# Last column of slots 0 to 3 moved between the tiles of slot 3, its weights loaded on their own

**Profile.** One profiled execution on the slowest core, in us unless ns is written; L12 is line 12 of the kernel. 1 busy time (PEld: TensorE's weight loads), 2 busy tenths in 40 slices (PEclk: granted clock), 3 DMA queues, 4 the chain that ended last, 5 costly groups with the idle time before them and its releaser, 6 DMA issues.

```text
span 163.9 us, 2088 instructions
## 1 busy us (share of the span) xinstructions
PE 159.3 (97%) x785; PEld 125.7 (77%) x785; DVE 141.5 (86%) x161; ACT 122.5 (75%) x80; POOL 1.7 (1%) x9
## 2 busy tenths in 40 slices
PE   8899999899999999999999999999999999999993
PEld 2578768688888886888888888788888888788871
DVE  0464797899996599999999999999999999977782
ACT  3139399699989999999999999929997986401110
POOL 4000000000000000000000000000000000000000
PEclk9999999999999999999999999999999999999999
DMA  4999999999999996899999762999999900000000
GB/s 166 353 414 414 419 399 418 422 415 399 428 424 420 412 419 189 358 430 424 420 424 420 302 230 68 384 356 332 410 318 352 386 10 0 2 0 4 4 0 1
DMA packets 8667, 48.12 MB, mean 294 GB/s; under 512 B 968, under 2 KB 1232, under 8 KB 4176
## 3 DMA queue, kind: packets, MB, share of 16 engines
q1 hardware_dynamic: 8648, 47.97, 73.7%
q10 hardware_dynamic: 8, 0.00, 0.0%
HBM read 47.97 MB, written 0.00 MB: 293 GB/s over the span
## 4 chain that ended last, share of the span: by engine, by line
PE 88%; DMA 8%; DVE 1%; SPq 1%; issue 0%
PE bank L691 84%; DMA raw<-x 4%; DMA raw<-x_first 3%; PE bank L365 2%; DVE x_cast L545 1%; PE bank L705 1%; PE bank L374 0%; PE bank L349 0%; DVE x_cast L589 0%; SPq L413 0%; PE bank L356 0%; SPq L415 0%; SPq L416 0%; PE bank L381 0%; PE bank L385 0%
## 5 line engine op out<-in xcount | busy, mean ns | idle before, releaser
L691 PE MATMUL bank<-x_cast,w_hi 128*128 128x512 f32 x320 | 101.7, 394 | 1.3 <-DVE x_cast L589 0.7
L691 PE MATMUL bank<-x_cast,w_lo 128*128 128x512 f32 x320 | 100.7, 391 | 0.0
L557 DVE SCALAR_TENSOR_TENSOR psq_acc<-raw,con,psq_acc 128x1024 f32<-128x1024 f32 x64 | 78.2, 1285 | 0.2 <-DMA raw<-x 0.2
L481 ACT ACTIVATE low_bits<-raw 128x4096 uint8<-128x4096 uint16 x20 | 72.4, 3619 | 4.1 <-DMA raw<-x 4.0
L691 PEld LDWEIGHTS bank<-x_cast,w_hi 128*128 128x128 f32 x320 | 59.7, 189 | 16.8 <-issue 3.5
L691 PEld LDWEIGHTS bank<-x_cast,w_lo 128*128 128x128 f32 x320 | 60.3, 189 | 12.8
L488 ACT CAST x_cast<-raw 128x2048 fp32r<-128x2048 f32 x19 | 36.3, 1910 | 6.8 <-PE bank L691 3.7
L545 DVE CAST x_cast<-raw 128x2048 fp32r<-128x2048 f32 x16 | 19.6, 1227 | 1.1 <-DMA raw<-x 1.1
L589 DVE CAST x_cast<-raw 128x1024 fp32r<-128x1024 f32 (+1 forms) x12 | 7.1, 602 | 8.1 <-DMA raw<-x_first 4.2
L537 DVE TENSOR_TENSOR w_lo<-raw,w_hi 128x1024 fp32r<-128x1024 f32 x8 | 9.8, 1223 | 4.6 <-ACT w_hi L472 4.6
L272 ACT ACTIVATE black<-bank,con 128x256 f32<-128x256 f32 (+1 forms) x6 | 3.3, 545 | 12.6 <-PE bank L691 12.6
(11 more groups left out here) (51 smaller groups left out, 29.6 us busy)
## 6 DMA issues: line engine op xcount, KB each, us to landing
raw<-x SPq DMA_DIRECT2D x35, 1024.0 KB, 8.0
raw<-x_first SPq DMA_DIRECT2D x9, 512.0 KB, 8.5
raw<-w SPq DMA_DIRECT2D x8, 512.0 KB, 9.6
raw<-w_pairs SPq DMA_DIRECT2D x3, 256.0 KB, 7.3
side<-stm SPq DMA_DIRECT2D x1, 512.0 KB, 12.2
raw<-slab SPq DMA_DIRECT2D x1, 384.0 KB, 3.0
raw<-x_block SPq DMA_DIRECT2D x1, 256.0 KB, 3.5
con<-consts SPq DMA_DIRECT2D x1, 249.0 KB, 8.7
```

The source lines that it names most:

```text
L481: nc.scalar.activation(low_bits[:, :, :], words.rearrange("p k (n h) -> p k n h", h=2)[:, :, :, 0], ACT.Copy, accum_out=low_sums[:, pair:p ...
L557: done = nc.vector.scalar_tensor_tensor(acc, x_raw[:, s % RING, kk], weight, acc, ALU.mult, ALU.add)
L691: return nc.tensor.matmul(bank[:, acc_bank(s // PER, m, b), :], (w_hi, w_lo)[part][:, tile_place(k), m * P:(m + 1) * P], x_cast[:, s % CAS ...
```

**Timings so far.**

| what | before |
|---|---|
| median of 3 runs | 165.62 us (165.45 to 166.11) |
| profiled execution, its own time | 165.72 us |
| span of that execution | 163.9 us |
| TensorE busy | 159.3 us (97%) |
| VectorE busy | 141.5 us (86%) |
| ScalarE busy | 122.5 us (75%) |
| TensorE's granted clock, mean | 0.998 |
| DMA rate in the slices from 8.2 to 28.7 us | 414, 414, 419, 399, 418 GB/s |
| idle time of TensorE that an engine or a load ended, in total | 2.5 us in four waits: 0.8, 0.7, 0.6 and 0.4 us |

**Reference program.**

```python
wp = wfts @ ft_w.T + ft_b                      # 1024 x 257
bp = bfts @ ft_w.T + ft_b
w, wpsqt = wp[:, :256], wp[:, 256:]
b, bpsqt = bp[:, :256], bp[:, 256:]
acc = stm * concatenate([w, b], axis=1) + (1.0 - stm) * concatenate([b, w], axis=1)
x = crelu(acc)                                 # clip to 0..1
x = crelu(x @ l1_w.T + l1_b)
x = crelu(x @ l2_w.T + l2_b)
x = x @ l3_w.T + l3_b
return x + (wpsqt + bpsqt) * (stm - 0.5)
```

**Patch.** The products of the last column for slots 0 to 3 now stand between the two tiles of slot 3 and no longer ahead of slot 4; those of slots 12 and 13 stay at the start of slot 15. Their weight column is now a tensor of its own (128 x 40, 20 KB), whose load ScalarE issues first of all; its three parts are made after the cast of tile 4 and no longer after tile 6. The other constants, 128 x 458, are loaded with the sides ahead of slot 16 (before: constants after tile 5, sides ahead of slot 10), and the bias of the last column is doubled at slot 20. The black part and the mix of phase 0 stand at slots 26 and 30. The loads of the first ten tiles read one packed tensor, in the same sizes and order. The branch for inputs with low bits (not taken with these inputs) goes by slots and not by chunks, and is three branches on TensorE instead of one.

```diff
-PE_PAIRS = {4: (0, 2), 15: (12,)}
+PE_PAIRS = {3 * KS + 1: (0, 2), 15 * KS: (12,)}
...
-ACT_BLACK = (23, 24)
-DVE_MIX = (23, 24)
+ACT_BLACK = (26, 30)
+DVE_MIX = (26, 30)
...
+LATE_LOADS = 16
...
             def load_first(t):
-                sp.dma_start(x_raw[:, t // KS, t % KS], x_first[t - 1]).then_inc(x_first_landed[t - 1], 16)
+                sp.dma_start(x_raw[:, t // KS, t % KS], head_part(head, f"x{t}")).then_inc(x_first_landed[t - 1], 16)
...
             load_first(5)
-            sp.dma_start(con[:, :], consts).then_inc(con_landed, 16)
             load_first(6)
...
-                if s == PER // 2:
+                if s == LATE_LOADS:
+                    sp.dma_start(con[:, 0:C_WP], consts).then_inc(con_landed, 16)
                     sp.dma_start(side[:, :], stm.partition_broadcast(P)).then_inc(side_landed, 16)
                 load_slot(s)
...
+            act.dma_start(con[:, C_WP:C_ALL], wp).then_inc(wp_landed, 16)
             for part in range(4):
                 first_hi_part(part)
...
-                dve.wait_ge(con_landed, 16)
+                dve.wait_ge(wp_landed, 16)
                 dve.wait_ge(psq_w_zeroed, 1)
...
-                if t == 3 * KS:
+                if t == 2 * KS:
                     set_up_psq()
...
                 if s == PER:
                     dve.wait_ge(side_landed, 16)
                     dve.wait_ge(psq_added, KS * psq_before(s))
+                    dve.wait_ge(con_landed, 16)
+                    nc.vector.tensor_scalar(psq_bias[:, :], con[:, C_BP:C_BP + 1], 2.0, None,
+                                            ALU.mult).then_inc(psq_bias_ready, 1)
...
             for s in range(2, BODY):
-                if s in PE_PAIRS:
-                    pe.wait_ge(psq_w_ready, 1)
-                    for first in PE_PAIRS[s]:
-                        psq_products(first)
...
                 for kk in range(KS):
+                    if KS * s + kk in PE_PAIRS:
+                        pe.wait_ge(psq_w_ready, 1)
+                        for first in PE_PAIRS[KS * s + kk]:
+                            psq_products(first)
...
                         with pe.If(general == 1):
-                            pe_general(pe)
+                            pe_general_phase(pe, 0)
+                        with pe.If(general == 1):
+                            pe_general_layers(pe)
+                        with pe.If(general == 1):
+                            pe_general_phase(pe, 1)
+                            pe.wait_ge(hidden1_ready[2], 1)
+                            pe.wait_ge(g_cast_zeroed, SPREAD)
```

More of the change, by code:

```diff
@@ L59 @@
                slice(2 * KC - KS, 2 * KC), slice(KC, 2 * KC - KS))
+HEAD_ROWS = ([("slab", HALF + COLS), ("block", COLS), ("w1", HALF), ("x1", WIDE), ("w2", KS * HALF), ("x2", WIDE),
+              ("x3", WIDE), ("w3", KS * HALF), ("x4", WIDE), ("w4", KS * HALF)]
+             + [(f"x{t}", WIDE) for t in range(KC + 1, FIRST * KS)])
+HEAD_WORDS = P * sum(words for _, words in HEAD_ROWS)
 ACT_CAST = {s for s in range(FIRST, SLOTS) if s % 2 == 1} | {24}
-PE_PAIRS = {4: (0, 2), 15: (12,)}
+PE_PAIRS = {3 * KS + 1: (0, 2), 15 * KS: (12,)}
 PE_PSQ = {s + h for firsts in PE_PAIRS.values() for s in firsts for h in range(2)}
@@ L93, with head_part @@
 C_ALL = C_WP + KT
+def head_part(head, name):
+    at = 0
+    for other, words in HEAD_ROWS:
+        if other == name:
+            return head[at:at + P * words].rearrange("(p n) -> p n", p=P)
+        at += P * words
 def casts_before(s, scalar):
@@ L117, with build @@
 PAIRS = pairs_until(SLOTS)
-def build(nc, slab, x_block, x_first, w_one, w_pairs, x, w, consts, stm, out):
+def build(nc, head, wp, x, w, w_slots, consts, stm, out):
     with ExitStack() as ctx:
@@ L140, in build @@
         psq_bias = sb("psq_bias", [P, 1], F32)
-        psq_slow = sb("psq_slow", [P, KC], F32)
+        psq_slow = sb("psq_slow", [P, KS], F32)
         ones = sb("ones", [P, P], F32)
@@ L187, in build @@
         con_landed = sem("con_landed")
+        wp_landed = sem("wp_landed")
         side_landed = sem("side_landed")
@@ L232, in build @@
         g_psq_w_ready = sem("g_psq_w_ready")
-        g_chunk_done = sem("g_chunk_done")
+        g_slot_done = sem("g_slot_done")
         g_phase_done = sem("g_phase_done")
@@ L408, in load_first @@
             def load_first(t):
-                sp.dma_start(x_raw[:, t // KS, t % KS], x_first[t - 1]).then_inc(x_first_landed[t - 1], 16)
+                sp.dma_start(x_raw[:, t // KS, t % KS], head_part(head, f"x{t}")).then_inc(x_first_landed[t - 1], 16)
             def load_first_weights(part):
[L412 to L416, removed]
+                sp.dma_start(first_raw(part), head_part(head, f"w{part}")).then_inc(w_first_landed[part - 1], 16)
+            sp.dma_start(raw[:, W_END - HALF:W_END + COLS], head_part(head, "slab")).then_inc(slab_landed, 16)
+            sp.dma_start(x_raw[:, 0, 0, COLS:WIDE], head_part(head, "block")).then_inc(x_block_landed, 16)
             load_first_weights(1)
@@ L448, in _ @@
                 for phase in range(PHASES):
[L449 to L453, removed]
+                    with sp.Fori(0, PER) as s:
+                        sp.wait_ge(g_slot_done, s + (PER * phase + 1))
+                        sp.dma_start(w_raw[:, 0, 0:KS], w_slots[s]).then_inc(g_landed, 16)
+                        sp.dma_start(x_raw[:, 0], x[s + phase * PER]).then_inc(g_landed, 16)
             sp.wait_ge(y_ready[1], 1)
@@ L567, in set_up_psq @@
             def set_up_psq():
-                dve.wait_ge(con_landed, 16)
+                dve.wait_ge(wp_landed, 16)
                 dve.wait_ge(psq_w_zeroed, 1)
-                wp = con[:, C_WP:C_WP + KT]
-                nc.vector.tensor_copy(psq_w[:, :, 0], wp).then_inc(setup_step, 1)
+                weights = con[:, C_WP:C_WP + KT]
+                nc.vector.tensor_copy(psq_w[:, :, 0], weights).then_inc(setup_step, 1)
                 dve.wait_ge(setup_step, 1)
-                nc.vector.tensor_tensor(psq_rest[:, 0, :], wp, psq_w[:, :, 0], ALU.subtract).then_inc(setup_step, 1)
+                nc.vector.tensor_tensor(psq_rest[:, 0, :], weights, psq_w[:, :, 0], ALU.subtract).then_inc(setup_step, 1)
                 dve.wait_ge(setup_step, 2)
@@ L581, in set_up_psq @@
                 nc.vector.tensor_copy(psq_w[:, :, 2], psq_rest[:, 1, :]).then_inc(psq_w_ready, 1)
-                nc.vector.tensor_scalar(psq_bias[:, :], con[:, C_BP:C_BP + 1], 2.0, None,
-                                        ALU.mult).then_inc(psq_bias_ready, 1)
             def cast_first(t, cols):
@@ L655, in _ @@
                     nc.vector.memset(psq_acc[:, :, :], 0.0).then_inc(g_zeroed, 1)
-                    with dve.Fori(0, NCH) as c:
-                        dve.wait_ge(g_chunk_done, c + (NCH * phase + 1))
-                        nc.vector.tensor_copy(psq_slow[:, :], con[:, bass.ds(c * KC + C_WP, KC)]).then_inc(g_psq_w_ready, 1)
+                    with dve.Fori(0, PER) as s:
+                        dve.wait_ge(g_slot_done, s + (PER * phase + 1))
+                        nc.vector.tensor_copy(psq_slow[:, :], con[:, bass.ds(s * KS + C_WP, KS)]).then_inc(g_psq_w_ready, 1)
                     dve.wait_ge(g_phase_done, phase + 1)
@@ L708, in psq_products @@
                 done.then_inc(psq_taken, 1)
[L710 to L736, removed]
@@ new lines, in pe_general_phase @@
+            def pe_general_phase(pe, phase):
+                if phase == 0:
+                    pe.sem_inc(g_slot_done, 1)
+                pe.wait_ge(g_zeroed, (2 * MT + BLKS + 1) * (phase + 1))
+                with pe.Fori(0, PER) as s:
+                    pe.wait_ge(g_landed, s * (2 * 16) + 2 * 16 * (PER * phase + 1))
+                    pe.wait_ge(g_psq_w_ready, s + (PER * phase + 1))
+                    for kk in range(KS):
+                        for b in range(BLKS):
+                            moving = x_raw[:, 0, kk, b * COLS:(b + 1) * COLS]
+                            for m in range(MT):
+                                nc.tensor.matmul(bank[:, acc_bank(phase, m, b), :], w_raw[:, 0, kk, m * P:(m + 1) * P],
+                                                 moving, start=False, stop=False, skip_group_check=True)
+                            last = nc.tensor.matmul(bank[0:1, PSQ_BANKS[phase] + b, :], psq_slow[:, kk:kk + 1],
+                                                    moving, start=False, stop=False, skip_group_check=True)
+                    last.then_inc(g_slot_done, 1)
+                pe.wait_ge(g_slot_done, PER * (phase + 1) + 1)
+                pe.sem_inc(g_phase_done, 1)
@@ L738, in _, with pe_general_layers @@
+            def pe_general_layers(pe):
+                pe.wait_ge(hidden0_ready[2], MT)
+                pe_psq(pe, 2)
+                for m in range(MT):
+                    last = pe_l1(pe, m, 0, BLKS, m == 0)
+                last.then_inc(l1_done[2], 1)
             some_w = nc.const_aps.tensor(1.0, [P, P], BF16)
@@ L843 @@
```

(19 more changed lines are left out.)

**After the run.** New time over old: 0.9953, so close to no change.

| what | before | after |
|---|---|---|
| median of 20 runs each, in turn on the same chips | 165.16 us | 164.45 us |
| ratio, 95% interval | | 0.9953 (0.9938 to 0.9968) |
| profiled execution, its own time | 165.72 us | 164.08 us |
| span of that execution | 163.9 us | 162.3 us |
| TensorE busy | 159.3 us | 158.6 us (98%) |

The kernel became faster by 0.71 us by the medians, 0.47% by the ratio. The three runs of before that the prediction started from had a median of 165.62 us; over 20 runs it is 165.16 us. The two profiled executions differ by 1.6 us, over twice the difference of the medians, so each trace is one draw from a scatter: single runs went from 164.43 to 166.11 us before and from 163.90 to 165.48 us after. One more run after took 167.28 us at a granted clock of 0.99; runs disturbed like it are left out of every ratio and mean of single runs here.

A forecast was written before the change was run, and what follows sets the result against it. The prediction took TensorE to set the end; from 165.62 us it subtracted 0.6 us for the wait at slot 6 and added 0.1 us for small rows at the head, giving about 165.1 us, range 164.5 to 165.7.

The forecast's parts named there:

- small rows: Head of the queue: the weight column's load adds 128 small rows while TensorE waits for tile 1, estimated 0 to 0.3 us.
- TensorE sets the end: Whole kernel: TensorE is busy 159.3 of 163.9 us, with only four waits of 0.8, 0.7, 0.6 and 0.4 us.
- The wait of 0.6 us at slot 6 goes: TensorE ahead of slot 6: its load lands 0.6 to 1.1 us sooner, so the wait vanishes, minus 0.6 us.
- An earlier issue alone brings little; the constants shorten the queue: Slot 6's load: issuing some 1.8 us earlier gains little in a full queue; constants leaving the head save about 0.57 us.
- Moving the mix is needed: Slot 26's cast: unmoved, the mix would partly lose the gain there; moved, that cast comes some 6 us sooner.

**Why the prediction was right in its direction and missed its range.**

**The main cause, as far as it goes.** No one part carries the 0.7 us. Two parts together agree with it: the first tiles read from one packed tensor, which start TensorE 0.35 us sooner in the mean, and the constants taken out of the head of the queue, which bring slot 6's load 0.55 us forward and so guard against a wait of about 1 us that only some executions have. Eleven traces, each with one execution, sort as in the table. The start is when TensorE begins tile 2; the rest is the span from there. A load lands in sixteen shares, and the trace has a mark on the load's semaphore for each; the table gives the fifteenth and the last mark of slot 6's load, in us after the start. The wait is TensorE's idle time ahead of slot 6.

| kernel | constants in the head | packed | ratio | start | 15th mark | last mark | wait | rest |
|---|---|---|---|---|---|---|---|---|
| before, first profile | yes | no | 1 | 10.16 | 17.61 | 19.15 | 0.60 | 153.7 |
| before, second profile | yes | no | | 10.17 | 17.62 | 17.90 | none | 152.6 |
| before, only the last column's products moved | yes | no | 0.9991 | 10.19 | 17.63 | 19.20 | 0.77 | 153.7 |
| before, only the tensor packed | yes | yes | 0.9994 | 10.01 | 17.60 | 18.01 | none | 152.8 |
| changed, constants and products back | yes | yes | 0.9989 | 9.62 | 17.65 | 18.31 | none | 152.8 |
| changed, constants back | yes | yes | 0.9969 | 10.24 | 17.64 | 17.80 | none | 152.8 |
| changed, separate tensors | no | no | 0.9984 | 10.70 | 17.07 | 17.37 | none | 152.6 |
| changed | no | yes | 0.9953 | 9.65 | 17.06 | 18.07 | none | 152.7 |
| changed, products back | no | yes | 0.9959 | 10.08 | 17.03 | 17.19 | none | 152.7 |
| changed, mix back | no | yes | 0.9965 | 9.89 | 17.06 | 17.83 | none | 152.6 |
| changed, small rows later | no | yes | 0.9969 | 10.25 | 17.37 | 18.09 | none | 153.0 |

With neither part the ratios are 1 and 0.9991; with the packed tensor alone the mean of three is 0.9984, with the constants out alone the one ratio is 0.9984; with both, the mean of four is 0.9962. Taken one by one they prove little: two of the three intervals with the packed tensor alone and the one with the constants out alone take in 1. Single runs sorted the same way have means of 165.23 us (neither, 114 runs), 164.92 us (packed alone, 36), 165.08 us (constants out alone, 12) and 164.63 us (both, 53). So the packed tensor is worth 0.32 us (95% interval 0.16 to 0.46), and the constants on top of it 0.29 us (0.12 to 0.46). This sorting was made after the result, the kernels of a group differ in other parts too, and without the 19 runs of the change itself the second difference is 0.17 us, with an interval that takes in 0. The traces give sums of the same size: the wait was there in two of six traces with the constants in the head, where the rest was 1.0 to 1.1 us longer, and in none of five without; the start was at 10.31 us in the mean of four traces with separate tensors and at 9.96 us in the mean of seven with the packed one. A third of 1.0 us and 0.35 us of start make 0.7 us. The third is two traces out of six, and the starts scatter by 0.6 us within one group, so each of the two sizes is rough, and the runs don't exclude a tenth or two from the other parts.

**"TensorE sets the end": right.** From tile 2 on the rest of the span was 152.6 to 152.8 us in eight of the eleven traces, whatever else changed.

**"The wait of 0.6 us at slot 6 goes": right in kind, read wrongly twice.** First, it isn't a fixed cost: the same kernel profiled again had none, with its load issued within 0.04 us of the same time. One trace had been taken for all executions. Second, where it does come it costs more than it says. The idle time is counted from the modelled end of the last product, but products follow one another faster than they last. TensorE's timeline in the first trace of before:

```profile
29.04 0.62 PE L691 MATMUL bank<-x_cast,w_hi 128*128 128x512 f32 x2
29.49 0.61 PE L691 MATMUL bank<-x_cast,w_lo 128*128 128x512 f32 x2
30.71 0.70 PE L691 MATMUL bank<-x_cast,w_hi 128*128 128x512 f32 x2 [0.60 <-DVE x_cast L545]
```

A pair lasts 0.61 us and the next begins 0.45 us after it, and from the last pair of slot 5 at 29.49 us to the first of slot 6 at 30.71 us it is 1.22 us. That is 0.77 us too much, not 0.60. The products and slots between the two groups of last-column products took 42.09 us (21.54 to 63.63), against 41.18 us without the wait (21.50 to 62.68): 0.91 us. The two errors lie on opposite sides, so it was luck that the term stayed near: 0.6 us in every execution was forecast, and about 1.0 us in a third of the traces was found.

**"An earlier issue alone brings little; the constants shorten the queue": right, and shown.** After TensorE's start on tile 2, fifteen of the sixteen shares of slot 6's load had landed at 17.60 to 17.65 us in all six traces with the constants in the head, whether the load was issued at 20.38 us or at 22.22 us. So the earlier issue moved nothing. Without the constants it was 17.03 to 17.07 us in four traces of five (17.37 us in the fifth, where the small rows came later): 0.55 us sooner, where 0.57 us had been forecast for the constants' bytes.

**Which execution waits: one share of sixteen comes late.** In the first trace of before fifteen shares of slot 6's load had landed by 27.77 us and the last landed at 29.31 us; in the second profile of the same kernel it was 27.79 and 28.07 us; with only the products moved, 27.82 and 29.39 us. The two waits are this one late share. The rate doesn't show it (410 GB/s from 20 to 30 us in the first profile of before, 408 in the second). The Trainium skill ("DMA: Bandwidth & Descriptors", "Why a DMA increments its semaphore by 16 and not by 1") says that a transfer runs on up to 16 engines that finish independently, and counts as landed only when the last has. The traces agree: in the first of before the last mark came 1.54 us behind the fifteenth. What holds the share up is seen less directly. At 22.8 to 25.8 us each of the eleven traces has one packet of 16 KB that the profile lists as `instruction` and that took some 1.07 us of one engine; in the first trace of before it is in the microsecond from 24 us:

```profile
q8 instruction: 1, 0.02, 6.7%
```

Set side by side in the order of landing, the marks of the loads of slots 5 and 6 lie apart by nearly one and the same time, but for one mark, which falls back by 1.51 to 1.58 us in seven of the traces. Where the wait came with only the products moved, it was the last of the sixteen that fell back; in the changed kernel it was the ninth. So the wait seems to come when the packet meets an engine that is already behind. The trace names no engine for a packet or a mark, so this stays an inference. If it holds, it also says what the constants buy. In the first trace of before, TensorE's product came 1.40 us after the landing and was due at 29.94 us, so a landing up to 18.4 us after the start would have done. A last share that falls back by 1.55 us lands 19.2 us after the start with the constants in the head and 18.6 us without them: by this estimate the wait at its worst shrinks from 0.8 to 0.2 us.

**The start: a term that was left out.** The prediction gave the small rows 0 to 0.3 us, put in 0.1 us, and had no term for the packed tensor. The small rows do reach the slab: in the mean of its sixteen marks it landed at 3.65 to 3.85 us in the five packed traces with the small rows ahead of it, and at 3.55 and 3.58 us in the two without. But with the small rows issued later tile 2 began at 10.25 us, later than the 9.65 us of the changed kernel, so no cost at the start is seen beyond the scatter. The packed tensor goes the other way. In the mean of sixteen marks tile 1's load landed at 6.31 to 6.51 us in seven traces with it and at 6.52 to 6.78 us in four without, and the start came 0.35 us earlier in the mean. The Trainium skill ("DMA: Bandwidth & Descriptors", "Issuing engines are not separate DMA queues") has transfers started by different engines interleave on the same 16 DMA engines; the later slab agrees.

**"Moving the mix is needed": true of some executions before, needless after.** With the mix at slots 23 and 24, the cast of slot 26 ended at 103.02 us in the kernel with only the tensor packed, and the products of phase 1 took 76.56 us instead of 76.39 us: 0.17 us lost. The first trace of before lost 0.13 us, the second nothing (76.39 us). In the changed kernel with the mix put back the cast ended at 102.00 us and nothing waited. The error was to move TensorE's need forward and to leave DVE where it was: DVE had come forward as well, and began that cast at 100.78 us.

**The steps that failed.** The forecast was 165.62 - 0.6 + 0.1, about 165.1 us, in a range of 164.5 to 165.7 us; the measured 164.45 us fell 0.05 us below it. Of the 0.67 us between sum and measurement, 0.46 us are the first number: 165.62 us was the median of three runs, and the median of 20 is 165.16 us. The other 0.21 us are the change itself, 0.71 us and not 0.5 us: the packed tensor stood at nothing in the sum, without a reason, and the runs gave it some 0.3 us. Either term put right would have kept the measured time in the range: from 165.16 us it would have gone from 164.0 to 165.2 us, with 0.3 us for the packed tensor from 164.2 to 165.4 us.

**What to carry to other kernels.**

Before a wait of one trace is entered as a term, look at how far single runs of the kernel lie apart: here they spread over 1.7 us, and a second profile of the same program had no such wait. Where a full queue feeds the engine that sets the end, take bytes out from ahead of the critical load: here 229 KB less brought it 0.55 us forward, and an issue 1.84 us earlier nothing. On an engine that overlaps its instructions, size a wait by the distance between starts, not by the idle time shown. Start a sum from the median of many runs: here that of three lay 0.46 us off.

**What the runs showed of the hardware.**

With the same sizes, order and queue, the first tiles arrived sooner out of one packed tensor than out of five: in the mean of its sixteen marks tile 1's load landed at 6.52 to 6.78 us with separate tensors (four traces), at 6.31 to 6.51 us with the packed one (seven). The last mark scatters more, and with it the cast of tile 1: 7.10 to 8.02 us and 6.86 to 7.57 us, which overlap.

A program without any change landed the same 1 MB load at 29.31 us in one execution and at 28.07 us in another, though fifteen of its sixteen shares had landed by 27.77 us in the one and by 27.79 us in the other.
